# A four-stage kernel in four blocks with loops, rewritten as one unrolled block whose stage heads are placed in the tails ahead

## Chip, cores and metric

One core of one Trainium2 chip. The metric is the device time of the whole kernel in microseconds (us), the median of several runs. TensorE is the matrix engine (PE in the rows), VectorE is DVE, ScalarE is ACT, GpSimd is POOL, SyncE (SP) only issues transfers. A row with a q (SPq) is the engine's queue, PEld is TensorE's loading of weights.

## What is computed

A tower of three layers on 16 sequences of 256 tokens with 512 channels, all in float32:

```python
K = 2.0 * jnp.einsum('chn,hnl->chl', Ct, V).real      # state space layer: V = exp(log(dA) * l), one kernel per channel
...
q = _apply_rope(q, cos, sin)                          # attention: 16 heads of 32, causal
attn = jnp.einsum('bqhd,bkhd->bhqk', q, k) * scale
probs = jax.nn.softmax(attn, axis=-1)
head_out = jnp.einsum('bhqk,bkhd->bqhd', probs, v).reshape(B, S, D)
...
topk_idx, topk_w = _router(x, router_w, e_bias)       # feed-forward: 32 experts, 4 of each token, 160 slots per expert
Xp = x[slots_token].reshape(E, C, d)
Y = jnp.einsum('eci,eid->ecd', jax.nn.silu(G) * U, W_down)
out = jnp.zeros((T, d), x.dtype).at[slots_token].add(Yf)
shared = jax.nn.silu(x @ shared_gate.T) * (x @ shared_up.T) @ shared_down.T
```

The input of attention and of the feed-forward layer is normalised (mean and variance of a row), and each layer's input is added to its output. The 4096 rows are tiled by 128.

## The kernel before

`build` calls four functions, one after the other, and each opens a block of its own. Between two blocks all engines meet, all tensors of the one are given up and those of the other are placed.

`state_space` (unrolled) makes the rows of the first layer in 8 chunks of 32 tokens, 4 steps each. Step n: VectorE's `low` and `combine` build powers in `q`, ScalarE's `scale` writes `scaled` and `turned` for it, TensorE multiplies `q` with `w` (which GpSimd builds, one per chunk) into `psk`, ScalarE's `evict` writes `kout`, and after each four steps SyncE stores `kout` to `h_dram` in 8 transfers. ScalarE runs two steps ahead of what it evicts. Chunk i holds tokens 32i to 32i+31 of every sequence, so the first 128 rows of batch 0 are complete after chunk 3, all rows only after chunk 7.

`attention` works in turns: turn b attends batch b and projects batch b+1. The turns -1, 0 and 15 are written out, the turns 1 to 14 are a loop of two (`turns`, `Fori`). A turn has four parts g=0 to 3 of four heads each: scores into `s0`, `s1a` and `s1b` (one product of 96 rows: high with high, high with low, low with high), `greatest` (VectorE), `exps` (ScalarE), `divide` (VectorE), `turn_p` (TensorE's transposes), `weigh` for the part before, and between them the projections q, k, v, their `rotate` and `turn_qk`, and the copies of the rotated q and k into `stack` (`fill`: SyncE for the high parts, GpSimd for the low ones). Each weight is split into a high part that ScalarE rounds (line 597, 128x2048) and a low part by VectorE (line 718), in turn -1, when TensorE waits for it. Every float32 product is three products of rounded parts.

`feed_forward` does 8 blocks of 512 rows: normalise, router logits and sigmoid (line 1215), choice of experts on VectorE (`pick_groups`, `pick_expert`), the place of each token in its expert's list (`count`, `give_slots`), the list written to `slot_table` by 16 indirect transfers from GpSimd per block (line 1063), and the shared expert (gate and up per f=0 to 3, then down per q=0 to 3). A turn "first" has no block, the loop covers 7 blocks, "last" is written out. In the loop GpSimd's program is: the power for the block ahead (`rstd`), the scatters of the block behind, a wait for their landing, and four additions of `ys` to `hres`. In block 0 of the loop the scatters are of an empty block (slots out of bounds).

`experts` loops over the 32 experts, four a loop: SyncE loads `wg`, `wu`, `wd` into one of 4 slots, GpSimd gathers the rows (lines 1530 and 1534: a copy of the two columns of indices, a wait, two indirect transfers), TensorE turns them (px), makes gate and up (peg, peu), and for the expert before down (pey); ScalarE scales y by the token's weight; GpSimd adds y to the output by two indirect transfers (lines 1547 and 1551), each expert after the landing of the one before.

Loops need waits on registers. For that every block raises each semaphore by START at its beginning (`start`, line 48, on SyncE), and the waits in a loop are on a register value; beside many stands a `sem_inc` of a pace semaphore, to keep the queue in order. The order of each engine's work is written out by hand.

## Time and profile before

| | us |
|---|---|
| median of 3 runs | 1560.52 (1557.31 to 1561.06) |
| the profiled execution | 1548.06 |
| its span, first to last instruction | 1546.4 |

| share of the span | busy |
|---|---|
| TensorE, products | 85% |
| VectorE | 66% |
| ScalarE | 46% |
| GpSimd | 36% |

All times below are us from the span's start. Stage 1 runs to 128, its results stored by 134; turn -1 of attention begins at 137 and the scores of turn 0 at 188; the turns end at 852; the feed-forward block begins at 857 and ends at about 1235; the experts run from 1239 to the end. A row of a timeline has the start, the duration, the engine, the line, the operation with its output and input, and, in brackets, the idle time of the engine ahead of it with what ended it.

### The profile page before, as it was taken

What the parts mean: (1) busy time and instruction counts of PE and PEld (TensorE: products, weight loads), DVE (VectorE), ACT (ScalarE), POOL (GpSimd) and SP (SyncE); (2) the same over time, 40 slices, a digit from 0 to 9 for tenths busy, and PEclk for the clock granted to TensorE, in tenths of its full rate; (3) what the DMA queues carried; (4) which work ended last, traced back from release to release, by engine and by line L of the source; (5) the groups of instructions that cost most, each with busy time, mean ns of one, the idle gap of its engine ahead of it and who ended that gap; (6) DMA issues with size and microseconds to landing.
All of it is one profiled execution on the core that took longest, in us unless ns stands there. A gap on an engine that the chain in (4) does not pass through costs nothing. (4 is left out here: it accounts for less than half of the span.)

```text
span 1546.4 us, 28100 instructions
## 1 busy us (share of the span) xinstructions
PE 1306.7 (85%) x8578; PEld 1049.4 (68%) x8578; DVE 1019.1 (66%) x2685; ACT 710.7 (46%) x2031; POOL 550.1 (36%) x639
## 2 busy tenths in 40 slices
PE   0773699999999999999997499999999359999894
PEld 0762577777777777777775277777777258778773
DVE  8982578888888888888885477887777323333331
ACT  1994256565655665665655232233322013333332
POOL 2891111101111111111110055555556526667663
PEclk9996899999999999999998699999999779999998
DMA  0356434333334444344431512333331077667762
GB/s 29 78 122 203 107 100 116 104 105 102 100 108 122 122 122 122 109 122 122 109 107 43 211 39 99 109 109 109 109 109 55 27 265 221 200 215 228 228 191 31
DMA packets 96863, 190.56 MB, mean 123 GB/s; under 512 B 22015, under 2 KB 39231, under 8 KB 95920
## 3 DMA queue, kind: packets, MB, share of 16 engines
q1 hardware_dynamic: 69104, 142.69, 30.3%
q0 software_dynamic: 23584, 36.80, 9.0%
q10 hardware_dynamic: 4128, 10.49, 1.8%
q8 instruction: 24, 0.39, 0.1%
q14 instruction: 23, 0.19, 0.0%
HBM read 105.39 MB, written 44.75 MB: 97 GB/s over the span
## 5 line engine op out<-in xcount | busy, mean ns | idle before, releaser
L548 POOL DMA_DIRECT2D stack<-tl x128 | 67.4, 533 | 348.6 <-DVE tl L652 345.6
L768 PE MATMUL pj<-wh_qkvo,xh 128*128 128x512 f32 x384 | 162.5, 423 | 18.2 <-DVE tl L652 8.8
L1063 POOL DMA_INDIRECT slot_table<-tw,slots x144 | 146.2, 1015 | 52.5 <-issue 44.4
L768 PE MATMUL pj<-wh_qkvo,xl 128*128 128x512 f32 x384 | 153.8, 400 | 0.0
L768 PE MATMUL pj<-wl_qkvo,xh 128*128 128x512 f32 x384 | 153.1, 399 | 0.0
L689 DVE TENSOR_SCALAR p<-p,rden 128x128 f32<-128x128 f32 (+1 forms) x512 | 135.5, 317 | 6.8
L1675 DVE COPY xTe<-px 128x320 f32<-128x320 f32 x64 | 28.4, 485 | 167.0 <-PE px L1584 167.0
L577 ACT ACTIVATE p<-s,nbias 128x128 f32<-128x128 f32 x256 | 90.5, 369 | 87.8 <-DVE nbias L679 87.8
L336 PE MATMUL psk<-q,w 64*64 64x128 f32 x1024 | 66.1, 280 | 61.3 <-DVE q L289 58.7
L1551 POOL DMA_INDIRECT out_h<-y,ytok x64 | 92.7, 1448 | 40.8 <-POOL ytok L1547 27.6
L336 PEld LDWEIGHTS psk<-q,w 64*64 64x64 f32 x1024 | 59.3, 137 | 67.9 <-POOLq L320 46.9
L768 PEld LDWEIGHTS pj<-wh_qkvo,xh 128*128 128x128 f32 x384 | 74.0, 193 | 42.6 <-DVE tl L652 17.0
L846 PE MATMUL pta<-ident,p 128*128 128x128 f32 x512 | 79.4, 278 | 7.5 <-DVE p L689 7.5
L768 PEld LDWEIGHTS pj<-wh_qkvo,xl 128*128 128x128 f32 x384 | 73.9, 193 | 17.1
L768 PEld LDWEIGHTS pj<-wl_qkvo,xh 128*128 128x128 f32 x384 | 74.3, 194 | 13.0
L610 ACT ACTIVATE pt<-ptb 128x512 f32<-128x512 f32 x64 | 38.1, 596 | 94.7 <-PE ptb L846 94.7
L613 ACT ACTIVATE pt<-pta 128x512 f32<-128x512 f32 x128 | 77.4, 605 | 7.7 <-PE pta L846 5.9
L1534 POOL DMA_INDIRECT xg<-xn_dram,xtok x64 | 65.3, 1021 | 39.9 <-POOL xtok L1530 30.1
L1597 PEld LDWEIGHTS peg<-xTe,wg 128*128 128x128 f32 x512 | 74.9, 194 | 6.4 <-issue 1.6
L1597 PE MATMUL peg<-xTe,wg 128*128 128x160 f32 x512 | 77.1, 305 | 2.3 <-DVE xTe L1675 2.3
L846 PEld LDWEIGHTS pta<-ident,p 128*128 128x128 f32 x512 | 59.9, 142 | 24.0 <-issue 10.9
L1597 PE MATMUL peu<-xTe,wu 128*128 128x160 f32 x512 | 75.0, 300 | 0.0
(229 smaller groups left out, 3679.1 us busy)
## 6 DMA issues: line engine op xcount, KB each, us to landing
stack<-th SPq DMA_DIRECT2D x256, 128.0 KB, 3.3
stack<-tl POOLq DMA_DIRECT2D x128, 128.0 KB, 3.8
wg<-in_gate SPq DMA_DIRECT2D x32, 512.0 KB, 3.6
wu<-in_up SPq DMA_DIRECT2D x32, 512.0 KB, 4.6
wd<-in_down SPq DMA_DIRECT2D x32, 512.0 KB, 3.9
x<-h_dram POOLq DMA_DIRECT2D x17, 512.0 KB, 4.1
h_dram<-kout SPq DMA_DIRECT2D x64, 128.0 KB, 3.1
hres<-h_dram SPq DMA_DIRECT2D x16, 512.0 KB, 4.4
```

Source lines behind the costliest of these rows:

```text
L336: last = nc.tensor.matmul(psk[n % 2][rows, m, :], w[rows, i % 3, r, j].rearrange("p a c -> p (a c)"), q[rows, i % 3, r, j], start=(r == 0) ...
L548: g.dma_start(stack[part * DH:(part + 1) * DH, t.other, k, h].bitcast(F32), tl[h * DH:(h + 1) * DH, k].bitcast(F32)).then_inc(low_stacked, 16)
L577: last = A(dst, src, ACT.Exp, bias=nbias[:, u, h:h + 1], accum_out=den[:, u, h:h + 1])
L610: A(pt0[:, :, P:S], ptb[:], ACT.Copy).then_inc(ptb_free, 1)
L613: A(dst, pta[:], ACT.Copy).then_inc(pta_free, 1)
L689: last = v.tensor_scalar(p[:, h], p[:, h], rden[:, u, h:h + 1], None, ALU.mult)
L768: last = mm(dst, a, b, start=(m == 0), stop=(m == len(parts) - 1))
L846: last = nc.tensor.transpose(dst[:, h, :], src[:, h, :], ident[:])
L1063: g.indirect_dma_start(table[:, :], bass.IndirectOffsetOnAxis(slots[:, q, k:k + 1].bitcast(U32), 0), tw[:, q, k, :], None, bounds_check=NE ...
L1534: g.indirect_dma_start(xg[:, k, h, :], None, xn_dram[:, :], bass.IndirectOffsetOnAxis(xtok[:, k, h:h + 1].bitcast(U32), 0), bounds_check=T ...
L1551: g.indirect_dma_start(out[:, :], bass.IndirectOffsetOnAxis(ytok[:, k, h:h + 1].bitcast(U32), 0), y[:, k, h, :], None, bounds_check=T - 1, ...
L1597: last = mm(dst[:, k, :], w[:, e.slot, c, k * P:(k + 1) * P], xT[:, u, c, :], start=(c == 0), stop=(c == NG - 1))
```

## The change

All four stages are now in one block, and every tensor is placed at the start. `share` lays the tensors of the stages over each other in three spaces: the weights' own space, so that the loads of one stage's weights don't meet the working tensors of the other, and the rest. Each stage is a set of five programs, one per engine, that are called one after the other; a stage calls a head of the next one in its tail. All loops are unrolled in Python, all waits are on constants, and `start`, the pace increments and the zero rows of turn 15 are gone. The diff, cut to what is new (each program's body is otherwise that of before, with `t.b`, `n` and `e` as numbers):

```diff
-START = 4
...
-def start(eng, made):
-    for s in made:
-        eng.sem_inc(s, START)
...
+    def sp_program(sp):
...
+        for i in range(3):
+            load(i)
+        attn.sp_constants(sp)
+        for i in range(NCHUNK):
+            if i == NCHUNK - 1:
+                wait_rows(sp, NCHUNK // 2)
+                attn.sp_first_rows(sp, 0)
+            sp.wait_ge(kout_ready, (i + 1) * NSLOT)
...
+            combine(n)
+            if n >= NSTEP - NSLOT:
+                attn.dve_first(dve, n - (NSTEP - NSLOT))
...
+        pe.wait_ge(q_low, NCHUNK)
+        attn.pe_first(pe)
...
+    def dve_first(dve, step):
+        if step == 0:
+            statistics(dve, 0, [0])
+        elif step == 3:
+            normalise(dve, 0, [0])
+            lower_w(dve, 0)
+            lower_x(dve, FIRST, 0)
+            lower_w(dve, 1)
...
+        def round_weights(k):
+            pool.wait_ge(w_loaded[k], 16)
+            g.tensor_copy(high(k).rearrange("p c d -> p (c d)"), staged(k)).then_inc(wh_ready, 1)
...
+            if t.b == NB - 2:
+                projected(sp, t, "q1")
+                ffn.sp_weights(sp, 0)
+            if t.projects and not t.first:
+                fill(sp, t, 1)
+            if t.b == NB - 2:
+                projected(sp, t, "k1")
+                ffn.sp_weights(sp, 1)
...
+        sp.wait_ge(s_full, (NB - 1) * (NG * 3) + 1)
+        ffn.sp_head(sp)
+        store(NB - 1, LAST + 1)
...
+                if t.b == NB - 2 and g == 3:
+                    ffn.lower_w(dve, 0)
+                if t.last:
+                    ffn.dve_head(dve, g)
...
+        ffn.pe_between(pe, 0)
+        weigh(NB * NG - 1, NG - 1, 1)
+        ffn.pe_between(pe, 1)
+        for u in range(2):
+            pe.wait_ge(pj_free[u], LAST)
+            out_proj(NB - 1, u)
...
+    def sp_head(sp):
+        sp.dma_start(xn[:], block_of(hrows, 0)).then_inc(x_in, 16)
+        for dst, src in ((rw, rw_in), (bias, bias_in), (tri, tri_in), (ones, ones_in), (iota, iota_in)):
+            sp.dma_start(dst[:], src[:]).then_inc(small_in, 16)
+        sp_weights(sp, 2)
+        sp.wait_ge(xn_ready, TQ)
+        sp.dma_start(block_of(xrows, 0), xn[:]).then_inc(xn_stored, 16)
...
+    def pe_head(pe, g, k):
+        if (g, k) == (2, 1):
+            turn_x(pe, 0, (0, 1))
+        if (g, k) == (3, 0):
+            turn_x(pe, 0, (2, 3))
+
+    def pe_between(pe, k):
+        if k == 0:
+            logits(pe, 0)
+        gate_or_up(pe, 0, 0, k)
+        if k:
+            scores(pe, 0)
+            for u in range(2):
+                pe.wait_ge(tp_free[u], 3)
...
+    def act_head(act, g):
+        if g == 0:
+            act.wait_ge(small_in, 80)
+            nc.scalar.activation(rwh[:], rw[:], ACT.Copy).then_inc(rwh_done, 1)
+        if g in (2, 3):
+            raise_x(act, 0, (2 * g - 4, 2 * g - 3))
+        if g == 3:
+            keep_logits(act, 0)
...
+    def dve_head(dve, g):
+        if g == 0:
+            lower_w(dve, 1)
+            ch.did(v.memset(carry[:], 0.0))
+        if g == 1:
+            statistics(dve, 0)
+            normalise(dve, 0)
+            dve.wait_ge(rwh_done, 1)
+            v.tensor_tensor(rwl[:], rw[:], rwh[:].bitcast(F32), ALU.subtract).then_inc(w_split, 1)
+        if g == 2:
+            lower_x(dve, 0, (0, 1))
+        if g == 3:
+            lower_x(dve, 0, (2, 3))
...
+            if n:
+                pool.wait_ge(slots_out, (n - 1) * PER_BLOCK_OUT)
+                scatter(n - 1)
...
+            if n == 2:
+                moe.sp_head(sp)
...
+    def sp_program(sp):
+        sp.wait_ge(stage.ffn.slots_out, stage.ffn.all_slots)
+        sp.dma_start(tab[:], table.rearrange("(g s) c -> g s c", s=HALF)).then_inc(tab_loaded, 16)
+        for e in range(R, NE):
+            load(sp, e)
...
+        def gather(e):
+            k = e % R
+            if e >= R:
+                pool.wait_ge(x_full, e - R + 1)
+            for h in range(2):
+                g.indirect_dma_start(xg[:, k, h, :], None, xn_dram[:, :],
+                                     bass.IndirectOffsetOnAxis(tokens[:, 2 * e + h:2 * e + h + 1].bitcast(U32), 0),
+                                     bounds_check=T - 1, oob_is_err=False).then_inc(x_loaded[k], 16)
```

`moe.sp_head` loads the weights of the first four experts. Turn -1 takes its uses in another order (xT0, q0, k0, v0, then xT1, q1, k1, v1), ScalarE issues the second half of its high stack copies, and the statistics of batch 1 stand behind the low parts of its q and k. GpSimd's programs begin with the rounding of the weights: in attention weight 0, the power of row tile 0, then weights 1 to 3; in feed-forward weights 0 and 1, then the fills, the power of block 0 and weight 2.

## Rows read from the trace of the kernel before

**Rows 1.** Windows by stage: us; busy us (count) per engine, PEclk, DMA share, GB/s.
```profile
188.00:816.00 628.00, 603.39 (x4125) 478.64 (x4126) 509.62 (x1363) 376.05 (x1320) 85.25 (x150) 1.00 0.39 112
889.00:1181.00 292.00, 278.27 (x1289) 215.32 (x1288) 220.36 (x708) 86.84 (x139) 160.32 (x179) 0.99 0.28 94
1263.00:1517.00 254.00, 236.09 (x1562) 202.32 (x1563) 89.94 (x153) 92.19 (x149) 160.69 (x171) 0.99 0.67 209
```

**Rows 2.** Waits of TensorE, 1262 to 1517: total us, times, longest us.
```profile
PE px L1584 <- DMA xg<-xn_dram,xtok: 17.4, 17, 2.2
```

**Rows 3.** Timeline of the end of the state space stage.
```profile
116.13 0.42 DVE L180 TENSOR_TENSOR q<-scaled,turned 128x256 f32<-128x256 f32 x1 [2.06 <-ACT turned L159]
...
119.42 14.14 SPq L133 DMA_DIRECT2D h_dram<-kout  x16
...
127.44 0.60 ACT L167 ACTIVATE kout<-psk 128x512 f32<-128x512 f32 x1 [1.93 <-PE psk L336]
```

**Rows 4.** Timeline of turn -1: first rounding of a weight, and first scores.
```profile
148.05 1.91 ACT L597 ACTIVATE wh_qkvo<-stage 128x2048 fp32r<-128x2048 f32 x1 [0.47 <-DMA stage<-in_wqkvo]
...
188.42 0.75 PE L829 MATMUL s<-stack 96*128 96x128 f32 x4
```

**Rows 5.** The page's transfers: engine and count, KB each, median us to landing.
```profile
xg<-xn_dram,xtok POOLq DMA_INDIRECT x64, 3.2
out_h<-y,ytok POOLq DMA_INDIRECT x64, 4.3
```

**Rows 6.** Timeline of VectorE: one operation in two feed-forward blocks.
```profile
1008.50 1.39 DVE L1356 TENSOR_TENSOR place<-place,iota 128x128 f32<-128x128 f32 x1
...
1207.76 0.28 DVE L1356 TENSOR_TENSOR place<-place,iota 128x128 f32<-128x128 f32 x1
```

**Rows 7.** Timeline from the last turn of attention to the first feed-forward block.
```profile
824.27 0.37 ACT L577 ACTIVATE p<-s,nbias 128x128 f32<-128x128 f32 x1 [0.69 <-DVE nbias L679]
...
825.29 0.40 SPq L505 DMA_DIRECT2D hres<-h_dram  x1
...
844.39 1.06 PE L846 MATMUL pta<-ident,p 128*128 128x128 f32 x4
...
859.30 0.38 SPq L1011 DMA_DIRECT2D xn<-h_dram  x1
...
866.45 0.31 ACT L1193 ACTIVATE rwh<-rw 128x128 fp32r<-128x128 f32 x1 [19.21 <-DMA iota<-in_iota]
...
888.85 0.40 PE L1096 MATMUL pg<-xh,wh_shared 128*128 128x512 f32 x1
```

**Rows 8.** Timeline of GpSimd in a feed-forward block, behind its 16 scatters.
```profile
1046.52 2.48 POOL L1084 TENSOR_TENSOR hres<-ys,hres 128x512 f32<-128x512 f32 x2 [1.53 <-DMA slot_table<-tw,slots]
```

**Rows 9.** Timeline from the last scatter to the first gathered rows.
```profile
1231.45 0.98 POOL L1063 DMA_INDIRECT slot_table<-tw,slots  x1 [0.30 <-issue]
...
1241.24 0.44 PE L1574 MATMUL px<-ident,tab 64*80 64x64 f32 x2 [23.91 <-DMA ident<-in_ident]
...
1252.29 1.30 PE L1584 MATMUL px<-ident,xg 80*128 80x80 f32 x8 [10.62 <-DMA xg<-xn_dram,xtok]
```

**Rows 10.** The chain that ended last, there: start, us, what.
```profile
1244.70 7.46 DMA xg<-xn_dram,xtok
```

**Rows 11.** Experts: TensorE's timeline, and groups with busy us, mean ns, idle before.
```profile
1361.68 2.33 PE L1597 MATMUL peg<-xTe,wg 128*128 128x160 f32 x16
...
L1551 POOL DMA_INDIRECT out_h<-y,ytok x64 | 92.7, 1448 | 40.8 <-POOL ytok L1547 27.6 <-issue 12.2 <-PE px L1584 0.9
L1534 POOL DMA_INDIRECT xg<-xn_dram,xtok x64 | 65.3, 1021 | 39.9 <-POOL xtok L1530 30.1 <-issue 7.6 <-ACT y L1649 1.2
```

**Rows 12.** Timeline of the end: the last y and the last addition.
```profile
1528.55 1.26 ACT L1649 ACTIVATE y<-pey,weight 80x512 f32<-80x512 f32 x2 [3.16 <-issue]
...
1537.34 1.41 POOL L1551 DMA_INDIRECT out_h<-y,ytok  x1 [0.30 <-issue]
```

**Rows 13.** The products of the state space stage, a straight stream: busy, idle before.
```profile
L336 PE MATMUL psk<-q,w 64*64 64x128 f32 x1024 | 66.1, 280 | 61.3 <-DVE q L289 58.7 <-POOLq L320 2.5
```

More of the change, by code:

```diff
@@ L2 @@
 import concourse.bass as bass
+from collections import namedtuple
 from concourse import mybir
@@ L23 @@
 LO, NHI = 128, 4
-START = 4
-def semaphores(nc, ctx):
-    made = []
-    def sem(name):
-        made.append(ctx.enter_context(nc.semaphore(name)))
-        return made[-1]
-    return sem, made
-def start(eng, made):
-    for s in made:
-        eng.sem_inc(s, START)
-class Chain:
-    def __init__(self, eng, sem, start=START):
-        self.eng, self.sem, self.base, self.n, self.start = eng, sem, 0, 0, start
-    def did(self, ins):
-        ins.then_inc(self.sem, 1)
-        self.n += 1
-    def wait(self):
-        self.eng.wait_ge(self.sem, self.base + self.n + self.start)
-    def step(self, ins):
-        self.did(ins)
-        self.wait()
-    def enter(self, i, per):
-        self.outer, self.per = self.base + self.n, per
-        self.base, self.n = self.outer + i * per, 0
-    def leave(self, trips):
-        assert self.n == self.per, (self.n, self.per)
-        self.base, self.n = self.outer + self.per * trips, 0
@@ L907 @@
 DI = 256
+NI = DI // P
 ROUTE_SCALE = 2.5
[L909 removed]
+R = 4
+TQ = 4
+TB = TQ * P
+NBLK = T // TB
 FAR = 1 << 20
[L913 to L1433 removed]
@@ new lines, with __init__, did, wait @@
+Programs = namedtuple("Programs", "sp pool act dve pe")
+class Chain:
+    def __init__(self, sem):
+        self.sem, self.n = sem, 0
+    def did(self, ins):
+        ins.then_inc(self.sem, 1)
+        self.n += 1
+    def wait(self, eng):
+        eng.wait_ge(self.sem, self.n)
+    def step(self, eng, ins):
+        self.did(ins)
+        self.wait(eng)
+def share(nc, ctx, name, *plans):
+    out, most = [], 0
+    for plan in plans:
+        with ExitStack() as own:
+            out.append([own.enter_context(nc.sbuf_tensor(*tensor)) for tensor in plan])
+        size = sum(-(-int(np.prod(shape[1:])) * (2 if dt == BF16 else 4) // 32) * 32 for _, shape, dt in plan)
+        most = max(most, size)
+    ctx.enter_context(nc.sbuf_tensor(name, [P, most // 4], F32))
+    return out
@@ L1699, in build @@
 def build(nc, c_in, params, wqkvo, rope_tab, ident_in, identb_in, mask_in, rw_in, bias_in,
           tri_in, ones_in, iota_in, shared_w, gate_in, up_in, down_in, out):
-    h_dram = nc.dram_tensor("h_dram", (T + S, D), F32, kind="Internal").ap()
+    h_dram = nc.dram_tensor("h_dram", (T, D), F32, kind="Internal").ap()
     h2_dram = nc.dram_tensor("h2_dram", (T, D), F32, kind="Internal").ap()
```

2645 lines of the change are left out of this document (1270 added, 1375 removed).

## Prediction, made before the change was run

> **What bounds the kernel now.** I read the windows first, one per stage: busy time of each engine, granted clock, DMA share. The attention turns keep TensorE busy for 603.39 of 628 us, the feed-forward blocks for 278.27 of 292, the experts for 236.09 of 254, all at a clock of 0.99 or 1.00 [rows 1]. These three stages take 1174 of the 1546 us and are near TensorE's pace; some 56 us of idle TensorE lie in them. The other 372 us are the state space stage (to 128 us, not bound by TensorE) and three passages: 128 to 188, 846 to 889 and 1232 to 1263. Then I read who TensorE waits for inside the stages: in feed-forward for ScalarE at the count of slots, among the experts for the gathered rows [rows 2], in attention, in many waits of under 1 us, for VectorE's division. Last come the timelines of the passages, where one chain of waits sets the length. So the change is read passage by passage, and each stage is asked which of its waits a constant or a missing operation touches.
>
> **State space to attention.** Before: the last result of stage 1 is out of PSUM at 127.44+0.60=128.0 [rows 3], the first scores start at 188.42 [rows 4], 60.4 us apart. In between come the end of the block, forty or so semaphore increments, 4 MB of weights, their rounding, seven projections in a row and the stack copies. After the change weights and tables are loaded at the start of stage 1, GpSimd rounds them, and the first 128 rows of batch 0 are treated ahead. But where they are placed has a price. SyncE loads these rows behind the stores of chunk 6. Those begin at 119.42 [rows 3]; the sixteen of that row are two chunks with an idle stretch between, eight take some 6 us, so the load goes out near 126 and lands near 129.4 (3.2 and 4.3 us are the landings of row transfers [rows 5]; I take 3.5). VectorE meets the wait for it right behind the combination of step 28, done near 117 (116.13 plus two of 0.42 [rows 3]). Queued behind that wait are the combinations of steps 29, 30 and 31, each needed by ScalarE's scaling two steps on, by TensorE and by the last eight stores. So stage 1 resumes at 130.6 (1.2 us of statistics) and needs its last three steps, some 9 us with TensorE back from an idle of 12 us: its end moves from 128.0 to about 139.5, 11.5 us late. From there: stores 6, landing 3, second row load 3.5, so 152; statistics, power and normalising 2.6; transposes, rounding, low part 2; q1 and k1 2.8 each; the rotation of k1 2.1 (the earlier work hides behind the load); transposes and copies, with v1 between, 6.2; the batch-1 statistics that GpSimd waits for ahead of its copies 2.5; eight stack copies 4, landing 3.8. Sum 28, first scores near 180. Gain **8**, bounds 2 (TensorE slow throughout, rotations queueing) and 15 (the row load lands before VectorE comes).
>
> GpSimd takes the rounding from ScalarE. Here the trace speaks against the change: one VectorE operation of 128x128 with two SBUF inputs (place with iota) takes 1.39 us beside GpSimd's additions and 0.28 without them [rows 6], and a weight's low part is such an operation. At most one rounding, some 2.4 us (ScalarE's take 1.91 [rows 4]), can stand in front of each low part; where they meet here, TensorE still waits for the transposed rows. I take 0 to 2 inside the bounds above. The Trainium skill, page "SBUF — State Buffer", section "SBUF: two separate sides", has it as a rule: a GpSimd operation that reads SBUF and a VectorE one with two SBUF inputs exclude each other for the whole instruction; by that rule the trace agrees, and seven roundings, all met and all on the path, would cost some 17 us, an estimate, which belongs to rival (a) below.
>
> **Attention turns.** The order of work is the same; the waits are on constants. TensorE is idle for 628-603.39=24.6 us there [rows 1], the latency of VectorE's division above all; no wait of TensorE falls on a loop's branch. Gain **1**, bounds 0 and 12 (half of the idle).
>
> **Attention to feed-forward.** Before, the first gate and up group is done and the second starts at 888.85 [rows 7]. After, nothing is left but to go on from the last turn. But that turn grows. In turn 14 VectorE waits for the first rounding, which follows a 1 MB load behind SyncE's copies: 1.5 us. In turn 15 ScalarE, behind the head groups of g=0, waits for the five small tables. They are issued behind the reload of hres at 825.29 [rows 7] and the 1 MB x load; before, the rounding of the router weights began 866.45-859.30=7.15 us after that x load was issued [rows 7], one table more than now. So ScalarE goes on at 825.3+1.5+0.4+6.6+0.4=834.2 instead of 824.27 [rows 7]: 9.9 late, and the exponentials of g=1 stand behind it. At the end of g=1 VectorE does statistics 3.0, waits 1.2 for the power, normalises 1.9 and splits the router weights 0.3, of which some 2 fit in its idle time: 4.5 more. Transposes and copies in g=2 and 3: 1; slower clock in the thinned turn: 2.5. The turn's last transposes, which ended at 844.39+1.06=845.4 [rows 7], end at 845.4+9.9+4.5+3.5=863.3. Then logits 3.3, two halves of the first group 5.6, the last weighting 1, scores 0.5 and a wait of 0.5 for the sigmoid, projections 5.6, with waits between them 1: 880.8+1 of cold clock=881.8. Gain 888.85-881.8=**7**, bounds 0 and 14.
>
> **Feed-forward blocks.** Seven blocks take 292 us, 41.7 each [rows 1]. They run in a circle: sigmoid, load of x, statistics, GpSimd's power, 16 scatters of the block ahead, the landing of the last one, addition to hres, then ScalarE's ys, logits, TensorE's count. The landing wait, 1.53 [rows 8], leaves the circle (the new wait for it stands before the next scatters, long met), and so do some 0.4 of register and pace instructions. TensorE's own work is 278.27/7=39.75 [rows 1], so it takes over just there: 6 x 1.9=11.4 in the six blocks with scatters. Block 0 loses its scatter of empty slots and becomes TensorE-bound: 2. Against it: after block 2 SyncE issues 6 MB of expert weights, just when ScalarE's x load goes out, which is in the circle; the gathers before, beside the same 6 MB, landed 4.3 later than their median (see below). Take 4. Gain **9.4**, bounds 4 and 14. In the last block the 16 last scatters stay on the path.
>
> **Feed-forward to experts.** The last scatter starts at 1231.45, TensorE turns the table at 1241.24, first rows at 1252.29 [rows 9]. After: scatter ends 1232.4, lands 1.5, table load 2.1 with 0.1 of wait: 1236.1, 5.1 earlier. The gathers: from the table's turning to the first rows 11.05 before, of which the second gather of expert 0 took 7.46 beside the weights against 3.2 [rows 5, 10], and the index copy 1. Gain 5.1+4.3+1=**10.4**, bounds 8 and 12.
>
> **Experts.** The window is that from the second up group to the last: 30 steps in 254, 8.45 each [rows 1]. A step without a wait is 7.68 (one up group starts at 1361.68 [rows 11], the one before at 1354.00). GpSimd has as much to do: gathers and additions (65.3+92.7)/32=4.94, waits for the index copies (30.1+27.6)/32=1.80, issue (7.6+12.2)/32=0.62 [rows 11], copies 0.3 or so: 7.7. The index copies and what waits for them go, leaving 5.6. An addition still waits for the one before: 4.3 landing [rows 5] plus 1.75 to its second half plus 0.2, 6.3 per step, still under 7.68. So the gathers come some 2 us earlier each step, and TensorE's wait for them, 17.4 in 17 waits of at most 2.2 [rows 2], mostly goes, with the clock dip it brings: 254-230.4=23.6, of which I keep 4.5 for landings of up to 6.6. Gain **19**, bounds 12 and 22.
>
> **Tail.** The last y is ready at 1528.55+1.26=1529.8 and the last addition starts at 1537.34 [rows 12], since GpSimd is behind. After, counted from the last up group (1516.75): y of expert 30 at +8.7, its second half at +10.5, landed +14.6, expert 31 at +14.8 and +16.5 instead of +20.6. Gain **4**, bounds 2 and 6.
>
> Sum 8+1+7+9.4+10.4+19+4=58.8. Against the profiled execution: 1548.06-58.8=1489.3, of which 1.7 lies outside the span. The median of the runs, 1560.52, is 12.5 above it; I take the gain in us as the same: **1501.7**.
>
> **Rivals.** (a) The work placed in the tails stalls them by more than it saves: both first passages gain 2 in all instead of 15, the 6 MB cost 10 instead of 4, experts keep 8 us of waits. 1501.7+13+6+4=1525. For it: the waits at 129 and 834 stand in the queues; against: what follows them is 20 us shorter. (b) Everything is tighter: register waits cost 12 us in the turns, the clock stays up, passages gain 8 more: 1482. For it: three dozen waits per turn and engine; against: the row of turn 0 and of loop turns show equal gaps. (c) Slower: the unrolled program. The 6976 matmuls of the three stages [rows 1] and as many weight loads, nearly all from loops, are now one straight stream. If TensorE had to wait for its instructions, the change would lose from 58.8/13.95=4.2 us per thousand; at 5.3 it is 1501.7+74=1576. Against: stage 1 is such a stream already, 1024 matmuls and as many loads, and of its 61.3 us of idle none is put to issue [rows 13]. The page "Runtime: NRT & Kernel Launch" of the Trainium skill, section "Instruction fetch mechanics", has a straight stream fetched ahead and a taken branch as the stall; by it the change could only gain, as in (b). (d) The constants and moves do nothing because other waits come last at once, within 0.3% of 1560: nothing in the passages supports it.
>
> **Numbers.** My sum 0.60, (a) 0.22, (b) 0.13, (c) 0.03, (d) 0.02. Range 1480 to 1526: it takes in (a) and (b) and most of the bounds (their ends all at once would be 1466 to 1533). A measurement of this kernel tells 0.3% apart, about 5 us. Faster 0.95, same 0.02, slower 0.03.
>
> **What would show it.** VectorE with a wait of some 12 us for the x rows near 117 and stage 1 ending near 139; first scores near 180; ScalarE waiting 8 to 10 us for a small table in turn 15; feed-forward sigmoids 40 us apart, one wider after block 2; first px some 4 us after the table is turned; 30 expert steps in about 235; TensorE's wait for xg under 6; the last addition 17 us after the last up group. Wrong would be waits for issue on TensorE in the turns, gathers still late at 5.6 us of GpSimd work per step, or a first passage shorter than 45 us.

## Result and profile after the change

The changed kernel takes 1522.91 us (median of four runs, 1520.9 to 1526.22) against 1560.17 of the kernel before (now four runs); the ratio is 0.9766, 95% interval 0.9745 to 0.9788. It is faster by 37 us; 58.8 were forecast. The time lies in the range of 1480 to 1526, near its upper end, but it is 21 us above the forecast itself. Its profiled execution takes 1520.9 us with a span of 1519.1, so the two profiled executions are 27.3 us apart, ten less than the medians. A second profile of the kernel before (first experiment) shows that its first one was a short one.

The path can be cut at seven events that both traces have. Each number of this table is the difference of the starts of two rows; for the kernel before they are in [rows 4, 7, 9, 11, 12].

| stretch (us) | before | after | gained | forecast |
|---|---|---|---|---|
| start to the first scores | 188.42 | 180.26 | 8.2 | 8 |
| to the second gate group of feed-forward block 0 | 700.43 | 699.01 | 1.4 | 1+7 |
| to the last scatter of slots | 342.60 | 337.06 | 5.5 | 9.4 |
| to the first turned rows of an expert | 20.84 | 10.42 | 10.4 | 10.4 |
| to the last gate and up group | 264.46 | 265.08 | -0.6 | 19 |
| to the last addition | 20.59 | 18.15 | 2.4 | 4 |
| to the end of the span | 9.06 | 9.12 | -0.1 | 0 |

The row of the kernel before for the last gate group (first line), and those of the changed kernel for the last scatter, the first turned rows, the last gate group and the last addition:

```profile
1516.75 2.33 PE L1597 MATMUL peg<-xTe,wg 128*128 128x160 f32 x16
...
1216.33 0.98 POOL L978 DMA_INDIRECT slot_table<-tw,slots  x1 [0.30 <-issue]
1226.75 1.30 PE L1450 MATMUL px<-ident,xg 80*128 80x80 f32 x8 [5.72 <-DMA xg<-xn_dram,tokens]
1491.83 2.34 PE L1463 MATMUL peg<-xTe,wg 128*128 128x160 f32 x16
1509.98 1.40 POOL L1417 DMA_INDIRECT out_h<-y,tokens  x1 [0.30 <-issue]
```

So 20 of the 31 us that are missing are missing among the experts, 7 between the first scores and feed-forward, 4 in the feed-forward blocks.

The rows answer to [rows 3, 4]. Timeline of the passage from the state space stage to attention:

```profile
116.05 0.41 DVE L279 TENSOR_TENSOR q<-scaled,turned 128x256 f32<-128x256 f32 x1
124.68 0.72 SPq L400 DMA_DIRECT2D x<-h_dram  x1
128.05 0.69 DVE L559 BATCH_NORM_STATS2 stat<-x 128x6 f32<-128x512 f32 x1 [11.58 <-DMA x<-h_dram]
...
129.85 3.72 POOL L456 CAST wh_qkv<-stage_qkv 128x2048 fp32r<-128x2048 f32 x2
133.52 2.08 POOL L456 CAST woh<-stage_o 128x2048 fp32r<-128x2048 f32 x1
133.77 3.97 DVE L575 TENSOR_TENSOR wl_qkv<-stage_qkv,wh_qkv 128x2048 fp32r<-128x2048 f32 x1
137.57 0.60 ACT L156 ACTIVATE kout<-psk 128x512 f32<-128x512 f32 x1 [1.15 <-PE psk L326]
139.40 2.28 DVE L575 TENSOR_TENSOR wl_qkv<-stage_qkv,wh_qkv 128x2048 fp32r<-128x2048 f32 x1
180.26 1.30 PE L789 MATMUL s<-stack 96*128 96x128 f32 x4
```

VectorE stands 11.58 us before the rows, TensorE with it, and the last result of stage 1 comes at 138.2 instead of 128.0. From there to the first scores it is 42.1 us instead of 60.4. The low part of a weight takes 3.97 us beside GpSimd's rounding and 2.28 without.

The last turn of attention, which answers to [rows 7] (timeline):

```profile
795.57 0.55 SPq L915 DMA_DIRECT2D stage_s<-in_shared_w  x1
804.67 1.90 POOL L949 CAST wh_shared<-stage_s 128x2048 fp32r<-128x2048 f32 x1 [3.04 <-DMA stage_s<-in_shared_w]
806.60 2.29 DVE L1203 TENSOR_TENSOR wl_shared<-stage_s,wh_shared 128x2048 fp32r<-128x2048 f32 x1 [5.70 <-POOL wh_shared L949]
...
821.72 0.38 SPq L424 DMA_DIRECT2D hres<-h_dram  x1
829.98 0.31 ACT L1136 ACTIVATE rwh<-rw 128x128 fp32r<-128x128 f32 x1 [9.56 <-DMA iota<-in_iota]
843.22 0.37 ACT L503 ACTIVATE p<-s,nbias 128x128 f32<-128x128 f32 x1 [6.20 <-DVE nbias L632]
858.48 1.06 PE L805 MATMUL pta<-ident,p 128*128 128x128 f32 x4
879.27 0.39 PE L1004 MATMUL pg<-xh,wh_shared 128*128 128x512 f32 x1
```

There are three stalls in it: VectorE in turn 14 for the first rounding, 5.70; ScalarE for the small tables, 9.56; ScalarE for the scores' maxima of g=2, 6.20, since VectorE is busy with the feed-forward rows. The last transposes start 678.2 us behind the first scores; before it was 656.0.

Windows of the experts, from the first turned rows to those of expert 31, and TensorE's waits and the transfers there (engine and count, KB, median us to landing); they answer to [rows 1, 2, 5]:

```profile
1226.75:1488.48 261.73, 243.37 (x1588) 209.64 (x1589) 88.39 (x152) 89.21 (x148) 151.56 (x119) 0.97 0.68 204
PE px L1450 <- DMA xg<-xn_dram,tokens: 22.0, 14, 5.7
POOL out_h L1417 <- DMA out_h<-y,tokens: 48.1, 15, 5.6
...
xg<-xn_dram,tokens POOLq DMA_INDIRECT x64, 4.7
out_h<-y,tokens POOLq DMA_INDIRECT x64, 4.0
```

TensorE's waits for gathered rows are 22.0-5.7=16.3 us in 13 beside the first one, hardly less than the 17.4 in 17 before. The gathers land in 4.7 us instead of 3.2. GpSimd now waits 48.1 us in 15 times for the landing of its own additions, where the kernel before waits 10.6 in 8 between the same events: most of what the copies took is spent in these waits. One step of it, with the order on GpSimd (addition, gather, addition) and SyncE's weights:

```profile
1460.66 1.42 POOL L1417 DMA_INDIRECT out_h<-y,tokens  x1 [0.30 <-issue]
1460.99 0.33 SPq L1383 DMA_DIRECT2D wg<-in_gate  x1
1461.36 0.45 SPq L1384 DMA_DIRECT2D wu<-in_up  x1
1462.38 0.99 POOL L1407 DMA_INDIRECT xg<-xn_dram,tokens  x1 [0.31 <-issue]
1463.67 0.33 SPq L1387 DMA_DIRECT2D wd<-in_down  x1
1463.68 0.97 POOL L1407 DMA_INDIRECT xg<-xn_dram,tokens  x1 [0.30 <-issue]
1470.30 1.44 POOL L1417 DMA_INDIRECT out_h<-y,tokens  x1 [5.64 <-DMA out_h<-y,tokens]
1471.53 0.74 PE L1450 MATMUL px<-ident,xg 80*128 80x80 f32 x8 [2.87 <-DMA xg<-xn_dram,tokens]
```

Addition, gather and 1.5 MB of weights go out within 3 us of each other, and the landing of the addition issued at 1460.66 lets the next one start only at 1470.3.

### The profile page after: what moved, and what is told of

It reads as the page before. It is cut to its first block, busy times and chain, and to the rows that moved or that the text cites. A ratio compares the mean times of both kernels' runs of the same rounds, so it can differ in the third digit from the quotient of the medians.

```text
span 1519.1 us, 24401 instructions
## 1 busy us (share of the span) xinstructions
PE 1302.1 (86%) x8578; PEld 1053.1 (69%) x8578; DVE 1033.2 (68%) x2679; ACT 694.6 (46%) x2023; POOL 527.2 (35%) x558
## 4 chain that ended last, share of the span: by engine, by line
PE 41%; issue 15%; DVE 12%; POOL 10%; ACT 10%; DMA 10%; SPq 0%; POOLq 0%; DVEq 0%; ACTq 0%
PE pj L737 14%; PE pj L748 6%; POOL slot_table L978 5%; DMA out_h<-y,tokens 4%; DMA xg<-xn_dram,tokens 4%; PE pta L805 3%; DVE p L642 2%; ACT turned L148 2%; ACT scaled L147 2%; PE pg L1004 2%; DVE tl L582 2%; PE pu L1004 2%; POOL out_h L1417 2%; PE s L789 2%; PE ptb L805 2%
## 5 line engine op out<-in xcount | busy, mean ns | idle before, releaser
L737 PE MATMUL pj<-wh_qkv,xh 128*128 128x512 f32 x384 | 159.9, 416 | 13.7 <-DVE tl L582 9.2
L737 PE MATMUL pj<-wh_qkv,xl 128*128 128x512 f32 x384 | 151.3, 394 | 0.0
L737 PE MATMUL pj<-wl_qkv,xh 128*128 128x512 f32 x384 | 150.5, 392 | 0.0
L1417 POOL DMA_INDIRECT out_h<-y,tokens x64 | 91.5, 1430 | 105.1 <-DMA out_h<-y,tokens 54.6
L326 PE MATMUL psk<-q,cw 64*64 64x128 f32 x1024 | 67.4, 284 | 70.1 <-DVE q L279 67.9
L326 PEld LDWEIGHTS psk<-q,cw 64*64 64x64 f32 x1024 | 60.6, 139 | 76.7 <-POOLq L311 46.4
L737 PEld LDWEIGHTS pj<-wh_qkv,xh 128*128 128x128 f32 x384 | 72.6, 189 | 37.0 <-DVE tl L582 15.6
L737 PEld LDWEIGHTS pj<-wh_qkv,xl 128*128 128x128 f32 x384 | 72.4, 189 | 16.9
L1407 POOL DMA_INDIRECT xg<-xn_dram,tokens x64 | 73.2, 1144 | 24.3 <-issue 19.2
L533 ACT ACTIVATE pt<-pta 128x512 f32<-128x512 f32 x128 | 76.8, 600 | 10.2 <-PE pta L805 9.4
L737 PEld LDWEIGHTS pj<-wl_qkv,xh 128*128 128x128 f32 x384 | 72.8, 190 | 12.4
## 6 DMA issues: line engine op xcount, KB each, us to landing
stack<-th SPq DMA_DIRECT2D x248, 128.0 KB, 3.8
stack<-tl POOLq DMA_DIRECT2D x128, 128.0 KB, 3.8
h_dram<-kout SPq DMA_DIRECT2D x64, 128.0 KB, 3.1
```

Source lines behind the costliest of these rows:

```text
L326: last = nc.tensor.matmul(psk[n % 2][rows, m, :], w[rows, i % 3, r, j].rearrange("p a c -> p (a c)"), q[rows, i % 3, r, j], start=(r == 0) ...
L533: A(dst, pta[:], ACT.Copy).then_inc(pta_free, 1)
L737: last = mm(dst, a, b, start=(m == 0), stop=(m == len(parts) - 1))
L1407: g.indirect_dma_start(xg[:, k, h, :], None, xn_dram[:, :], bass.IndirectOffsetOnAxis(tokens[:, 2 * e + h:2 * e + h + 1].bitcast(U32), 0), ...
L1417: g.indirect_dma_start(out[:, :], bass.IndirectOffsetOnAxis(tokens[:, 2 * e + h:2 * e + h + 1].bitcast(U32), 0), y[:, k, h, :], None, boun ...
```

## Experiments

Where a stretch of the table above is named, it is measured in the same way. Each kernel is the changed one with the edit shown, unless it says otherwise.

**The kernel before, a second profile.**

> The kernel before, profiled a second time, because its profiled execution (1548.06) is 12.5 us under the median of its runs (1560.52), so that the gain by the two profiles is 27 us and by the medians 37. If the first profile was a lucky one, this one lies at 1555 to 1562 and a stage shows the difference: I expect the experts (264.5 us from the first turned rows to the last up group in the first profile; 270 to 276 here), since nothing else in the kernel depends on how transfers fall. If profiling itself shortens the kernel before, it lies at 1548 again, with every stage as in the first profile.

Measured: 1563.17 us (ratio 1.0021, 0.9992 to 1.005), span 1559.4, 13 more than in the first profile. First scores at 190.53 (+2.1); first scores to first sigmoid 696.7 (+1.2); first to last sigmoid 296.8 instead of 292.8; first turned rows to those of expert 31 265.5 instead of 261.1; from there to the last addition 25.2 instead of 23.9. So the first profile was a short one, and not by the experts alone, as I had expected: they are a third of it, the rest is spread over all stages. Against this profile the change gains 40 us, against the first 27; the medians' 37 are between them. By the second profile the gains of the seven stretches are 10.3, 5.4, 7.0, 10.2, 5.0, 2.5 and -0.1 (in the order of the table). A difference in the table that is under some 5 us says little by itself; among the experts both readings, -0.6 and 5.0, are far from the 19.

**Index copies put back.**

```diff
+            g.tensor_copy(xtok[:, k], tokens[:, 2 * e:2 * e + 2]).then_inc(xpicked, 1)
+            pool.wait_ge(xpicked, e + 1)
...
-                                     bass.IndirectOffsetOnAxis(tokens[:, 2 * e + h:2 * e + h + 1].bitcast(U32), 0),
+                                     bass.IndirectOffsetOnAxis(xtok[:, k, h:h + 1].bitcast(U32), 0),
```

(and the same for the additions with `ytok`)

> The changed kernel with the two index copies of each expert (tokens to xtok and ytok, with their waits) put back on GpSimd. Theory of the prediction: GpSimd's work per step is what delays the gathers, so the copies cost some 19 us: 1542. Rival (order): the gather of expert e+4 stands behind the additions of expert e, which wait for y of e and for the landing of the additions before, and it lands beside the weight loads; the copies only shift GpSimd within a step that is lost anyway. Then 1520 to 1529, and TensorE still waits some 16 us in 13 times or more for the gathered rows.

Measured: 1530.55 us (1528.94 to 1532.27), 7.6 above the changed kernel. From the first turned rows to those of expert 31: 268.6 instead of 261.7. The gathers land in 3.7 us, TensorE's waits for them are 27.1 in 18, the first among them. So the copies cost 7 us, not 19; what they leave free on GpSimd is mostly given back, because the gathers then land later: the first of the two goes out 2.0 us (median of 28) behind SyncE's latest load of `wg`, 3.7 with the copies and 4.1 in the kernel before. It also shows that something else of the change costs the experts 3 to 7.5 us (268.6 with the copies, against 261.1 and 265.5 in the two profiles of before); no run separates what.

**Each gather one expert earlier.**

```diff
-            if e and e + R - 1 < NE:
-                gather(e + R - 1)
+            if e + R < NE:
+                gather(e + R)
             add(e)
```

> The changed kernel with each gather issued one expert earlier on GpSimd (gather of e+4 ahead of the additions of e instead of behind them; the slot of xg is free by then). Rival (order): the waits for the gathered rows (16.3 us in 13) and the clock dips behind them go; from the first turned rows to the last up group 267 becomes 240 to 245: 1497 to 1501. Rival (contention): the transfers themselves are the limit, the gathers or the weights still come late, gain under 8 us: 1515 or more. Theory of the prediction: GpSimd's 5.6 us per step are enough already, so nothing changes: 1523.

Measured: 1502.04 us (1499.48 to 1503.57), 21 below the changed kernel. The windows, the only wait of TensorE for gathered rows that is left, and the landing of the gathers:

```profile
1231.43:1469.09 237.66, 235.56 (x1589) 207.07 (x1589) 88.41 (x152) 88.83 (x148) 148.81 (x117) 0.99 0.73 225
PE px L1450 <- DMA xg<-xn_dram,tokens: 5.7, 1, 5.7
...
xg<-xn_dram,tokens POOLq DMA_INDIRECT x64, 3.2
```

From the third on all steps are 7.7 us, TensorE's own pace. GpSimd does the same work and waits for the landing of its additions nearly as long as ever (44.9 in 20). So neither GpSimd's work nor the chain of additions sets the pace; what did was the place of the gather behind an addition that waits for y and for a landing. The edit changes two things at once: the gather has a whole step more to land, and it goes out 4.4 us behind the latest load of `wg` instead of 2.0. This answers the second and the third expectation: the transfers are no limit once they are issued a step ahead, though they move 225 GB/s now instead of 204.

**Half of the weights** (half of each expert's weights isn't loaded from expert 4 on).

```diff
-        sp.dma_start(wg[:, k], gate_in[:, e]).then_inc(gu_loaded[k], 16)
+        sp.dma_start(wg[:, k, 0:nc_], gate_in[:, e, 0:nc_]).then_inc(gu_loaded[k], 16)
```

(the same for `wu` and `wd`; `nc_` is 2 of 4)

> The changed kernel where, from expert 4 on, only half of each expert's weights is loaded (0.75 instead of 1.5 MB; the other half of the buffers keeps old values, so the numbers computed by those experts are others). If the weight loads beside the gathers make them land late (median 4.7 us against 3.2 before the change), the landing falls to 3 to 3.5 us and TensorE's waits for the gathered rows fall from 16 to under 8 us: 1508 to 1513. Rival: the landing is set by GpSimd's own queue (additions and gathers one behind the other); then it stays over 4 us and the waits stay over 12 us: 1519 to 1523.

Measured: 1501.06 us (1500.58 to 1501.55, two runs); waits for the gathered rows 7.3 in 4, 5.7 of it the first.

```profile
1229.25:1469.20 239.95, 236.31 (x1589) 206.89 (x1590) 88.36 (x152) 88.89 (x148) 149.99 (x119) 0.99 0.52 131
...
xg<-xn_dram,tokens POOLq DMA_INDIRECT x64, 3.4
```

In the old order, with half the weights, the gathers still go out 1.4 us behind a load of `wg`, but land in 3.4 us, and the waits are gone. GpSimd's wait for the landing of its additions falls too, from 48.1 to 22.6 us; the run does not tell how much each of the two gave. The late gather and the weights beside it are both needed for the stall: take away either, and 21 or 22 us come back. The Trainium skill, page "DMA: Bandwidth & Descriptors", section "Issuing engines are not separate DMA queues", says that transfers started by SyncE, ScalarE and GpSimd run on the same DMA engines and interleave; the trace agrees, by 4.7 against 3.4 us.

**First rows earlier.**

```diff
-            if i == NCHUNK - 1:
+            if i == NCHUNK - 3:
                 wait_rows(sp, NCHUNK // 2)
```

> The changed kernel with the load of the first 128 rows issued by SyncE two chunks earlier (ahead of the stores of chunk 5, the rows being complete after chunk 3). By the prediction VectorE's wait of 11.6 us at step 28 disappears, and stage 1 ends at 128 to 129 instead of 138.2; the first scores come 8 to 10 us earlier than 180.26, so 1513 to 1515. Rival: what comes after stage 1 has its own end (weights rounded late, landing of the last stores and the second row load), and the first scores come less than 4 us earlier: 1519 or more.

Measured: 1514.84 us (1509.22 to 1517.71). VectorE goes from step 28 to the statistics and on without a wait, and the scores begin 8.45 us earlier (timeline):

```profile
116.13 0.41 DVE L279 TENSOR_TENSOR q<-scaled,turned 128x256 f32<-128x256 f32 x1
116.46 0.68 DVE L559 BATCH_NORM_STATS2 stat<-x 128x6 f32<-128x512 f32 x1
...
171.81 1.31 PE L789 MATMUL s<-stack 96*128 96x128 f32 x4 [4.74 <-DMA stack<-tl]
```

Stage 1 ends at 127.7. The stall of 11.6 was worth 8.4; the passage, 8 us shorter with it, is 17 us shorter without it.

**Small tables earlier.**

```diff
                 ffn.sp_weights(sp, 1)
+                sp.wait_ge(s_full, (NB - 1) * (NG * 3))
+                ffn.sp_small(sp)
```

(and `sp_head` no longer issues them)

> The changed kernel with the five small tables (rw, bias, tri, ones, iota) issued by SyncE right after the last scores of turn 14 instead of behind the reload of hres and the x load in turn 15. ScalarE's wait of 9.6 us in turn 15 disappears. If that stall lies wholly on the path (as the prediction has it), the stretch from the first scores to the first sigmoid, 692.9 us, becomes 683 to 685: 1513 to 1515. Rival: VectorE's statistics of the feed-forward rows stand next and wait for the x load, which is issued at the same time as before and lands some 7 us later, so only 3 to 5 us come back: 1518 to 1520.

Measured: 1522.61 us (1517.7 to 1523.52), profiled execution 1517.7. First scores to first sigmoid 684.7 instead of 692.9, all of what the first theory expects; ScalarE has no wait for a table left, and VectorE's waits now have this row:

```profile
DVE stat L1186 <- DMA xn<-h_dram: 2.8, 1, 2.8
```

But the median shows nothing of it. In the profile the feed-forward blocks are 1.7 longer (three blocks of 41.7 and more beside the first, instead of two), the rest is later by 1 us in three places. Beside the changed kernel's own two medians, 1522.91 and 1525.3, a gain of 3 us would be seen at best. The stretch is settled by the trace, the gain in the whole kernel is not.

**Low parts of the feed-forward weights later.**

```diff
-                if t.b == NB - 2 and g == 3:
-                    ffn.lower_w(dve, 0)
...
         if g == 0:
-            lower_w(dve, 1)
+            lower_w(dve, 0)
```

(`lower_w(dve, 1)` goes to g=1, behind the statistics)

> The changed kernel with VectorE's low part of the first feed-forward weight moved from turn 14 to the first part of turn 15, and that of the second from the first to the second part, where VectorE waits for ScalarE and for GpSimd's power. VectorE's wait of 5.7 us in turn 14 goes; the first exponentials of turn 15 come 3.5 to 4 us earlier. If ScalarE's wait for the small tables, whose issue hangs on the same stream of events, moves along with them, the stretch to the first sigmoid shrinks by 3 to 4 us: 1519. Rival: SyncE issues the tables behind the reload of hres, which depends on TensorE's output projection; if another thing holds it, ScalarE's wait grows by what was gained: 1522 to 1523.

Measured: 1527.58 us (1521.85 to 1531.26). First scores to first sigmoid 695.2, no gain. VectorE is free, and its first maximum still comes at 812.00 instead of 812.33, since another wait has taken the place (timeline):

```profile
797.49 6.62 SPq L408 DMA_DIRECT2D stack<-th  x8
803.93 1.89 POOL L947 CAST wh_shared<-stage_s 128x2048 fp32r<-128x2048 f32 x1 [2.33 <-DMA stage_s<-in_shared_w]
810.67 1.29 PE L787 MATMUL s<-stack 96*128 96x128 f32 x4 [2.94 <-issue]
812.00 0.69 DVE L632 TENSOR_REDUCE nbias<-s 128x4 f32<-128x512 f32 x1 [3.47 <-PE s L787]
```

SyncE's copies of k into the stack are issued behind the 1 MB load of the first weight and the reload of hres. TensorE waits for something ahead of the scores, which the profile does not name; the kernel with four repairs, below, moves the load.

**Landing wait back in feed-forward.**

```diff
                 scatter(n - 1)
+                pool.wait_ge(slots_out, n * PER_BLOCK_OUT)
```

> The changed kernel with GpSimd's wait for the landing of its 16 scatters put back ahead of the additions to hres in the feed-forward blocks. By the prediction this wait is on the circle: the sigmoids go from 40.0 to 41.6 us apart in the six blocks with scatters, some 9 us in all: 1532. Rival: VectorE waits for the same landing anyway (2.3 us ahead of its write of tw in five blocks) and TensorE's own work is 39.8 per block, so less than 3 us in all: 1523 to 1526.

Measured: 1537.82 us (1532.99 to 1543.02). First to last sigmoid 293.6 instead of 285.6, 8 us in six blocks. GpSimd has the wait again (1.19 us where it was 1.53 [rows 8]):

```profile
954.74 4.94 POOL L999 TENSOR_TENSOR hres<-ys,hres 128x512 f32<-128x512 f32 x4 [1.19 <-DMA slot_table<-tw,slots]
```

So this wait was on the circle, by some 1.3 us a block. In the profile the other 4 us are spread over the kernel, at most 1.7 in one stretch. The median is 12 to 15 us above those of the changed kernel; what of it lies beyond the 8 is not explained.

**The changed kernel again.**

> The changed kernel unaltered, on the chip and beside the runs of the three that follow, as their measure and as a second profile of it. 1519 to 1526 by its earlier runs; the first scores at 180 to 182, the stretch to the first sigmoid 692 to 695, 10.4 from the last scatter to the first turned rows, 260 to 265 from the first to the last turned rows. If one of these stretches differs by more than 3 us from the first profile, a difference of that size between two kernels proves nothing for it.

Measured: 1525.3 us (1521.46 to 1530.79), ratio 0.9783 (0.9746 to 0.982), span 1519.7. First scores at 180.2, then 694.7 to the first sigmoid, 284.2 to the last, 10.5 at the passage to the experts, 261.1 among them: all within 2 us of the first profile.

**Expert weights late.**

```diff
-            if n == 2:
-                moe.sp_head(sp)
...
+        sp_head(sp)
         sp.wait_ge(stage.ffn.slots_out, stage.ffn.all_slots)
```

> The changed kernel with the 6 MB of weights of the first four experts issued at the end of SyncE's feed-forward program instead of behind the store of block 2. By the prediction this gives back 4 us in the feed-forward blocks and costs 4.3 us and more at the gathers: the distance of the sigmoids behind block 2 falls from 41.9 to 40, and the 10.4 us from the last scatter to the first turned rows become 15 to 20. Rival for the first part: the wide distance is a dip of TensorE's granted clock (0.84 over the first 6 us of that block), which shows in blocks without any load as well; then it comes and goes from run to run and the load costs nothing. Time 1526 to 1533.

Measured: 1527.2 us (1526.11 to 1529.66). The passage to the experts is 13.7 instead of 10.4, because beside the weights the last scatters land later: SyncE can issue the load of the table only 5.4 behind the start of the last scatter, 2.2 in the changed kernel. From the turned table to the first rows it is 6.14 in both: the last weight load goes out at 1210.82 here and the first gather at 1228.05, so the two don't meet, and the cost that the prediction named for a meeting isn't tested by this run. The distance of the sigmoids behind block 2 is 40.3; with the load there it is 41.9, 41.8 and 41.4 in three profiles, in the second and third of which the clock is 1.00 over the whole block. So the load does cost the feed-forward blocks something, 1.1 to 1.6 us, and a dip alone does not explain it.

**Four repairs together.**

```diff
-            if t.b == NB - 2:
-                projected(sp, t, "q1")
-                ffn.sp_weights(sp, 0)
...
+                sp.wait_ge(s_full, (NB - 1) * (NG * 3))
+                ffn.sp_small(sp)
                 projected(sp, t, "k1")
+                ffn.sp_weights(sp, 0)
                 ffn.sp_weights(sp, 1)
```

(with the edits of the first rows, the gathers and the low parts)

> The changed kernel with four repairs: the first rows loaded two chunks earlier, the small tables behind the last scores of turn 14, both first feed-forward weights behind the copies of k instead of one ahead of them (with their low parts on VectorE in turn 15), and each gather one expert earlier. If the stalls are those that the traces name and they add up: 8 (first rows) + 8 (tables) + 3 (copies no longer behind a 1 MB load) + 24 (gathers) = 43 us, 1480. Rival: the stalls in turn 15 cover each other, and the feed-forward weights, now later, hold the first projections; then 1485 to 1490.

Measured: 1484.15 us (1482.38 to 1487.39), ratio to the kernel before 0.952 (0.9476 to 0.9564), 41 us under the changed kernel beside it. Experts 238.2, first scores at 172.4, first scores to first sigmoid 686.9. Starts of the exponentials of turn 15, us behind the first scores, out of the timelines of ScalarE:

```
                  g=0     g=1     g=2     g=3
before           629.2   635.9   643.1   650.8
changed          632.8   649.9   663.0   673.2
small tables     631.1   639.2   655.1   665.4
four repairs     628.5   639.0   655.5   665.7
```

With the weight behind the copies g=0 is where it was in the kernel before: the 1 MB load ahead of them was the cause of the wait that was left when only the low part was moved. But g=1 does not profit, and the way from g=1 to g=2 takes 16 us in both: VectorE's statistics, GpSimd's power and the normalising of the feed-forward rows. So the stalls cover each other here, as the rival had it: the turn and its passage give 7.8 us instead of the 11 named (694.7 against 686.9), though of the 43 in all only 2 are missing.

**And the feed-forward rows earlier.**

```diff
                 ffn.sp_weights(sp, 1)
+                sp.wait_ge(s_full, (NB - 1) * (NG * 3) + 1)
+                ffn.sp_rows(sp)
```

(and `sp_head` no longer issues this load)

> As the one before, and the load of the first feed-forward rows is issued at the first scores of turn 15, ahead of the store of turn 14 and the reload of hres. VectorE's wait of 2.8 us for these rows (seen where the tables were early) goes: 2 to 3 us less than the kernel before this one, 1477. Rival: the rounding of the weights and the power on GpSimd, and the landing of weights 0 and 1 issued just ahead, take its place, and nothing changes.

Measured: 1487.11 us (1483.04 to 1490.67), no better. First scores to first sigmoid is 685.2, 1.7 less than in the kernel before it, which has a wait of 1.4 for these rows; the feed-forward blocks are 3.6 longer, four of them over 41.5 instead of one. The two can't be told apart; the version to keep is the one with four repairs.

## Why the prediction was right or wrong

**State space to attention** (8 forecast, 8.2 measured). The stall is where it was put: 11.58 us where 12 were named, stage 1 at 138.2 instead of 139.5, first scores 180.26 instead of "near 180" (the terms of the prediction's sum add up to 28.8, not 28, which makes it 180.8); and without it the gain doubles. The rounding on GpSimd cost what the bound allowed, 3.97-2.28=1.7 us at one place. A rounding ran from 133.52 to 135.60; the low part that began beside it at 133.77 ended at 137.74, 2.14 us behind it, which is nearly the 2.28 of one that meets none. By the rule of the page "SBUF — State Buffer" of the Trainium skill, section "SBUF: two separate sides", which the prediction named, the low part waits for the rounding that it meets, and the trace agrees.

**Attention turns** (1, measured 0.2: the last exponentials of turn 14 begin 615.5 us behind the first scores before and 615.2 after). So the register waits cost the turns nothing that can be seen. TensorE's waits put to issue are 2.5 us in the whole kernel, so the unrolled stream doesn't starve it; rival (c) is out.

**Attention to feed-forward** (7, measured 1.2 with the turns' 0.2 taken off; about 5 by the second profile of the kernel before). The mechanism was right and its sizes were too small. The term that was mis-sized is the landing of the transfers: the first weight took 9.1 us to GpSimd, beside the reload of hres and eight stack copies, so that VectorE stood 5.70 instead of 1.5, and the load in front of the copies of k held the scores nearly as long. ScalarE went on at 829.98; on the clock of the kernel before, with the 8.2 us gained earlier added, that is 838.1 instead of 834.2. From the exponentials of g=1 to those of g=2 it is 13.1 us instead of 7.2, 5.9 more where 4.5 were named. The turn grew by 678.2-656.0=22.2 us instead of 17.9.

**Feed-forward blocks** (9.4, measured 5.5). From the second block on they went as forecast: 40.0 to 40.3 us where the clock stays up, and the landing wait put back costs 8 in six blocks. The 6 MB cost 1.1 to 1.6 instead of 4. What was missed are two things: a dip of the clock that adds 1.6 to 1.9 in some blocks, and the last block. There a gap of 2.96 us on GpSimd, put to issue, follows the first scatter of the last 16, on the path; before, the like gap of 3.58 us fell into the 16 ahead of them, off it:

```profile
1194.44 0.97 POOL L978 DMA_INDIRECT slot_table<-tw,slots  x1 [0.77 <-POOL tw L972]
1198.37 0.98 POOL L978 DMA_INDIRECT slot_table<-tw,slots  x1 [2.96 <-issue]
```

All twelve profiles of unrolled kernels have it there, 2.95 or 2.96 long. They also have one of 2.97 in turn 13, off the path, ahead of the second of four stack copies:

```profile
752.79 1.46 POOL L472 DMA_DIRECT2D stack<-tl  x3 [2.97 <-issue]
```

Counted in the rows, GpSimd has issued 128 transfers ahead of this gap and 256 ahead of the other, in all twelve. The second stands ahead of the 114th scatter, and so it does in the kernel before, where 16 scatters of an empty block come first and the 114th lies one block earlier. So the gap follows the number of transfers issued and not the last block; whether fewer transfers ahead of it would move it was not run. Ahead of the 385th transfer there is no such gap (0.3 us), so it isn't simply every 128th, and what makes it stays open.

**Feed-forward to experts** (10.4, measured 10.4). The scatter to the turning of the table is 4.28 instead of 4.65, from there to the first rows 6.14 instead of 5.75. The weights issued late cost 3.3 of it, by the landing of the last scatters.

**Experts** (19 with bounds of 12 and 22, measured -0.6, or 5.0 by the second profile of the kernel before). This is the step that failed, and the prediction had named its sign: gathers still late though GpSimd has less work per step. It took GpSimd's work per step (7.7 with the copies, 5.6 without) for what decides when a gather goes out, and concluded that the gathers come 2 us earlier and TensorE's waits go. In its place two things together decide, the order on GpSimd and the weight loads that the gather meets. The gather of e+4 stands behind the additions of e, and these wait for y and for the landing of the additions before. Taking the copies out was worth 7 us, but it brought the gather to where SyncE issues the next weights, and its landing went from 3.7 to 4.7; an addition took up to 9.3, where the longest before took 6.6. The prediction had taken 4.3 us for every landing of an addition and let landings of gathers go to 6.6 without asking what they would meet. Gathers one expert earlier bring the 31 steps from 261.7 to 237.7 us; the 19 forecast would have made 242.1 of the 261.1 before. So the waits could go as it had said, by another edit than the one it trusted.

**Tail** (4, measured 2.4). The last addition comes 18.15 us behind the last up group instead of 16.5: y of expert 30 was held by the landing of the additions of 29, the same term.

**The rivals.** The time is near that of rival (a), 1525, and its reason is not the one found: the first passages gave 9.4 instead of its 2, the 6 MB cost 1.5 instead of its 10, while the experts kept nearly all their waits (16.3 us) and not 8 us of them. That the time lies in the range is in part luck. The gain of the experts lies far outside its own bounds. And the prediction took the gain by the profiles for that by the medians: the 27.2 us that the first two profiles show, taken off 1560.5, would have been 1533, outside the range. The medians gained ten more because the first profile of the kernel before was a short one.

## What to carry to other kernels

An engine that is not busy can still be late: ask in which place of its program a transfer stands, and what the instruction ahead of it waits for, before you count its work. Moving a gather one step ahead of an addition that waits gave 21 us; taking a quarter of the engine's work away gave 7. A stage head placed in a tail needs its loads landed well before its first use, and not in front of small transfers that someone waits for now: five small tables, and a load of 128 rows, each issued too late, made their stretch 8 us longer (for the tables the median of the whole kernel doesn't show it). And profile the kernel before twice before a gain is split over its stages: two profiles of it differed by 13 us here.

## What the runs showed of the hardware that was not expected

TensorE's granted clock falls in some feed-forward blocks and not in others, after the same idle stretch. Shortly ahead of the first gate group of six of the eight blocks TensorE is idle for 1.33 or 1.36 us, and then (windows of 6 us from a microsecond before three sigmoids of the changed kernel, columns as in [rows 1]):

```profile
953.78:959.78 6.00, 6.00 (x27) 4.97 (x27) 5.69 (x21) 1.65 (x3) 1.50 (x2) 1.00 0.44 147
993.80:999.80 6.00, 6.00 (x20) 4.75 (x20) 5.69 (x21) 1.27 (x2) 1.48 (x2) 0.72 0.59 190
1035.68:1041.68 6.00, 6.00 (x27) 4.96 (x27) 5.69 (x21) 1.65 (x3) 1.50 (x2) 1.00 0.50 147
```

For some products the clock is at its lower level, 1.2 GHz, and they take 0.63 us instead of 0.39. A block with such a dip is 41.7 instead of 40.0 to 40.3 long (41.9 where the 6 MB are loaded beside it). In its second profile the same program has the dip at the last sigmoid alone, though TensorE is idle for 2.58 us ahead of one of the others; the first has it at three. The kernel before is uneven as well, by 13 us between two profiles, a third of it among the experts, where the waits for gathered rows are 31.6 us in 20 instead of 28.0 in 18, the first among them.
